# Fourier attention scores: a bit-trick seed and a cubic on ScalarE in place of VectorE's reciprocals

## The edit

ScalarE's near reciprocal gets another constant, and the division becomes a cubic in the scaled denominator: ScalarE makes `line` = LINE - den_f, and `bowl` = (den_f + BOWL)^2 + FLOOR in two passes; GpSimd multiplies num_f by line and that by bowl. VectorE's reciprocals and GpSimd's `den_pair` and `num_x` go. A constant factor GAIN enters the scale of the first square. GpSimd's score of the head before now stands ahead of the scaling of `den8`.

```diff
-NEAR_RECIP = float(0x7EF311C7)
+NEAR_RECIP = float(0x7EB50000)
+LINE, BOWL, FLOOR, GAIN = 1.0305907726287842, -0.5152953863143921, 0.2652903199195862, 14.196002006530762
...
-            def ratios(i):
-
-                pool.wait_ge(num_x_done, i + 1)
-                pool.wait_ge(rec_done, 2 * i + 2)
-                wait(pool, sq_done, i)
-                nc.gpsimd.tensor_tensor(ratio[:, :, :], num_x[:, :, :], rec_pair[:, :].unsqueeze(1).to_broadcast([P, 2, L]),
-                                        ALU.mult).then_inc(ratio_ready, 1)
+            def score(i):
+
+                pool.wait_ge(line_made, i + 1)
+                pool.wait_ge(num_f_done, i + 1)
+                nc.gpsimd.tensor_tensor(line, num_f, line, ALU.mult).then_inc(num_line_done, 1)
+                pool.wait_ge(num_line_done, i + 1)
+                pool.wait_ge(bowl_made, 2 * i + 2)
+                nc.gpsimd.tensor_tensor(bowl, line, bowl, ALU.mult).then_inc(ratio_ready, 1)
...
                 side(2 * i + 2)

+                if i:
+                    score(i - 1)
                 pool.wait_ge(scale_done, i + 1)
                 pool.wait_ge(den8_done, i + 1)
                 nc.gpsimd.tensor_tensor(den8, den8, scale_f, ALU.mult).then_inc(den_scaled, 1)
                 pool.wait_ge(den_scaled, i + 1)
-                fold(den_f[:, :, :], den8, L).then_inc(den_f_done, 1)
-                pool.wait_ge(den_f_done, i + 1)
-                if i:
-                    ratios(i - 1)
-                wait(pool, rec_done, 2 * i)
-                nc.gpsimd.tensor_tensor(den_pair[:, :], den_f[:, 0, :], den_f[:, 1, :], ALU.mult).then_inc(den_pair_done, 1)
+                fold(den_f, den8, L).then_inc(den_f_done, 1)
                 pool.wait_ge(num8_done, i + 1)
                 nc.gpsimd.tensor_tensor(num8, num8, scale_f, ALU.mult).then_inc(num_scaled, 1)
                 pool.wait_ge(num_scaled, i + 1)
-                fold(num_f[:, :, :], num8, L).then_inc(num_f_done, 1)
-                pool.wait_ge(num_f_done, i + 1)
-                nc.gpsimd.tensor_tensor(num_x[:, :, :], num_f[:, :, :], den_f[:, ::-1, :], ALU.mult).then_inc(num_x_done, 1)
+                fold(num_f, num8, L).then_inc(num_f_done, 1)
...
+            def make_bowl(i, part):
+
+                if part == 0:
+                    act.wait_ge(den_f_done, i + 1)
+                    wait(act, sq_done, i)
+                    nc.scalar.activation(bowl, den_f, ACT.Square, bias=cubic_col[:, 1:2]).then_inc(bowl_made, 1)
+                else:
+                    act.wait_ge(bowl_made, 2 * i + 1)
+                    nc.scalar.activation(bowl, bowl, ACT.Identity, bias=cubic_col[:, 2:3]).then_inc(bowl_made, 1)
+
+            def make_line(i):
+
+                act.wait_ge(den_f_done, i + 1)
+                wait(act, ratio_ready, i)
+                nc.scalar.activation(line, den_f, ACT.Identity, bias=cubic_col[:, 0:1], scale=-1.0).then_inc(line_made, 1)
...
                 if u % 2 == 1 and 0 <= u - 7 < 2 * NHEAD:
                     copy_av((u - 7) // 2)
+                if u % 2 == 0 and 0 <= u - 4 < 2 * NHEAD:
+                    make_line((u - 4) // 2)
+                    make_bowl((u - 4) // 2, 1)
                 side(u, 1)
                 if this:
                     sines(u, "nB")
...
                 if u % 2 == 1 and 0 <= u - 5 < 2 * NHEAD:
                     first_square((u - 5) // 2)
+                if u % 2 == 1 and 0 <= u - 3 < 2 * NHEAD:
+                    make_bowl((u - 3) // 2, 0)
                 side(u, 2)
...
-            def divide_one(n):
-
-                i, cols = n // 2, slice(n % 2 * P, (n % 2 + 1) * P)
-                dve.wait_ge(den_pair_done, i + 1)
-                wait(dve, ratio_ready, i)
-                nc.vector.reciprocal(rec_pair[:, cols], den_pair[:, cols]).then_inc(rec_done, 1)
...
                 if this:
                     times_den(u, "dC", taken["dB"])
-                if 3 <= u < NUNIT + 3:
-                    divide_one(u - 3)
```

More of the change, by code:

```diff
@@ L138, in build @@
         head = sb("head", [P, 4, 2, L])
-        num_f, den_f, num_x, ratio = (head[:, i] for i in range(4))
-        den_pair = sb("den_pair", [P, L])
-        rec_pair = sb("rec_pair", [P, L])
+        num_f, den_f, line, bowl = (head[:, i] for i in range(4))
+        cubic_col = sb("cubic_col", [P, 3])
         score2 = sb("score2", [P, 2, L])
@@ L206, in build @@
         den_scaled = sem("den_scaled"); num_scaled = sem("num_scaled"); den_f_done = sem("den_f_done")
-        den_pair_done = sem("den_pair_done"); num_x_done = sem("num_x_done")
-        num_f_done = sem("num_f_done"); rec_done = sem("rec_done")
+        bowl_made = sem("bowl_made"); line_made = sem("line_made"); num_line_done = sem("num_line_done")
+        num_f_done = sem("num_f_done")
         ratio_ready = sem("ratio_ready"); sq_done = sem("sq_done"); w4_ready = sem("w4_ready")
@@ L346, in _ @@
             nc.gpsimd.memset(recip_col[:, :], -NEAR_RECIP).then_inc(consts_set, 1)
+            nc.gpsimd.memset(cubic_col[:, 0:1], LINE).then_inc(consts_set, 1)
+            nc.gpsimd.memset(cubic_col[:, 1:2], BOWL).then_inc(consts_set, 1)
+            nc.gpsimd.memset(cubic_col[:, 2:3], FLOOR).then_inc(consts_set, 1)
             for j in range(NOP):
@@ L352, in _ @@
                            allow_small_or_imprecise_dtypes=True).then_inc(r_iota, 1)
-            pool.wait_ge(consts_set, 5)
+            pool.wait_ge(consts_set, 8)
             def layer_scale(k, b):
@@ L433, in quotient @@
                 wait(pool, scale_done, i)
+                wait(pool, den_f_done, i)
                 fold(den8, den[j], 2 * L).then_inc(den8_done, 1)
                 pool.wait_ge(taken["nC"], 2 * i + 2)
+                wait(pool, num_f_done, i)
                 fold(num8, num[j], 2 * L).then_inc(num8_done, 1)
                 side(2 * i + 2)
+                if i:
+                    score(i - 1)
                 pool.wait_ge(scale_done, i + 1)
@@ L475, in _ @@
                 if t == 3:
-                    ratios(NHEAD - 1)
+                    score(NHEAD - 1)
                 if 2 <= t < NSLOT - NUNIT:
@@ L494, in _ @@
             load(w_v_sb[:, :], w_v, s_w2, 1)
-            act.wait_ge(consts_set, 5)
+            act.wait_ge(consts_set, 8)
             act.wait_ge(s_rpow, 4)
@@ L672, in first_square @@
                 wait(act, w4_ready, i)
-                nc.scalar.activation(score2[:, :, :], ratio[:, :, :], ACT.Square, scale=r_pow[:, 3:4]).then_inc(sq_done, 1)
+                nc.scalar.activation(score2[:, :, :], bowl, ACT.Square, scale=r_pow[:, 3:4]).then_inc(sq_done, 1)
             def second_square(i):
@@ L786, in _ @@
                     dve.wait_ge(s_rpow, n)
-                nc.vector.tensor_tensor(r_pow[:, n:n + 1], a, a, ALU.mult).then_inc(s_rpow, 1)
+                nc.vector.scalar_tensor_tensor(r_pow[:, n:n + 1], a, GAIN if n == 3 else 1.0, a, ALU.mult,
+                                               ALU.mult).then_inc(s_rpow, 1)
             def tile(n):
```

## What the kernel has to compute

```python
diff = q[:, :, :, None, :] - k[:, :, None, :, :]
near0 = jnp.abs(diff) < 1e-08
safe = jnp.where(near0, jnp.float32(1.0), diff)
s = jnp.where(near0, R, jnp.sin(R * safe) / safe)
score = jnp.prod(s, axis=-1)          # over the 16 channels of a head
a4 = score ** 4
attn = a4 / (jnp.sum(a4, axis=-1, keepdims=True) + EPS)
out = jnp.einsum('bhqk,bhkd->bhqd', attn, v)
```

## Where the time went without the edit

| | before |
|---|---|
| time, median of 3 | 1491.84 us |
| profiled execution: its time, its span | 1493.49 us, 1491.7 us |
| busy, share of the span: VectorE (DVE) | 1209.6 us, 81% |
| GpSimd (POOL) | 1140.9 us, 76% |
| TensorE (PE) | 1072.2 us, 72% |
| ScalarE (ACT) | 1004.6 us, 67% |
| VectorE products `den` L956, x384 | 461.2 us, 1216 ns each |
| VectorE products `num` L949, x384 | 443.0 us, 1198 ns each |
| GpSimd `num_x` L454, x64 | 81.3 us, 1270 ns each |
| GpSimd `ratio` L426, x64 | 81.3 us, 1271 ns each |
| GpSimd `den_pair` L448, 600 to 856 us, x14 | 10.2 us, 729 ns each |
| GpSimd waiting for the scale ahead of L441 | 68.5 us |

### Its profile

The page is one execution under the profiler, slowest core; times in us unless marked ns, Lnnn a source line. Parts: engine busy times, 40 slices in busy tenths (PEclk is TensorE's granted clock), DMA queues, the critical chain, the costliest instruction groups (busy, mean ns, idle before and its releaser), DMA issues.

```text
span 1491.7 us, 17307 instructions
## 1 busy us (share of the span) xinstructions
PE 1072.2 (72%) x4820; PEld 516.8 (35%) x4820; DVE 1209.6 (81%) x1560; ACT 1004.6 (67%) x1499; POOL 1140.9 (76%) x925
## 2 busy tenths in 40 slices
PE   4565766666676667676767676666677699999998
PEld 3112322222232223222322232212222466666666
DVE  0799999989988998899889998998999556564343
ACT  2676777777777777787777777777767566554332
POOL 3399899998998899899989998999979946542000
PEclk9999999999999999999999999999999899999999
DMA  2400000000000000000000000000000000000000
GB/s 69 100 8 25 11 6 20 15 9 7 23 14 8 7 24 12 8 6 21 12 8 12 18 13 6 13 18 9 7 5 1 2 1 3 1 1 1 8 8 15
DMA packets 29077, 20.79 MB, mean 14 GB/s; under 512 B 6572, under 2 KB 25622, under 8 KB 28982
## 3 DMA queue, kind: packets, MB, share of 16 engines
q1 hardware_dynamic: 28406, 19.43, 4.8%
q10 hardware_dynamic: 576, 0.26, 0.1%
HBM read 12.33 MB, written 7.34 MB: 13 GB/s over the span
## 4 chain that ended last, share of the span: by engine, by line
PE 39%; DVE 27%; issue 20%; ACT 7%; POOL 6%; SPq 1%; DVEq 0%; DMA 0%; POOLq 0%; ACTq 0%
DVE num L949 17%; PE pair L1332 11%; DVE rec_pair L963 6%; PE pair L1494 4%; PE pair L1482 4%; PE pair L1344 4%; PE pair L1174 3%; ACT den L647 2%; DVE den L956 2%; PE pair L1304 2%; PE pair L1429 2%; PE pair L1388 2%; PE pair L1402 2%; ACT pair L660 2%; POOL eight L441 1%
## 5 line engine op out<-in xcount | busy, mean ns | idle before, releaser
L1332 PE MATMUL pair<-q_op,k_op 10*128 10x512 bf16 x2048 | 532.5, 603 | 381.7 <-DVE num L949 306.5
L956 DVE SCALAR_TENSOR_TENSOR den<-pair,den 128x1024 f32<-128x1024 f32 x384 | 461.2, 1216 | 59.3 <-PE pair L1332 56.6
L660 ACT ACTIVATE pair<-pair 128x1024 f32<-128x1024 f32 x384 | 381.9, 1006 | 143.2 <-PE pair L1332 142.1
L949 DVE SCALAR_TENSOR_TENSOR num<-pair,num 128x1024 f32<-128x1024 f32 x384 | 443.0, 1198 | 27.0 <-ACT pair L660 27.0
L1332 PEld LDWEIGHTS pair<-q_op,k_op 10*128 10x128 bf16 x2048 | 96.7, 100 | 742.6 <-DVE num L949 422.2
L647 ACT ACTIVATE den<-pair 128x1024 f32<-128x1024 f32 x128 | 131.1, 1024 | 125.0 <-PE pair L1332 125.0
L441 POOL TENSOR_TENSOR eight<-eight 128x1024 f32<-128x1024 f32 x64 | 150.3, 2349 | 68.7 <-ACT eight L666 68.5
L419 POOL TENSOR_TENSOR head<-eight 128x512 f32<-128x512 f32 x128 | 162.9, 1273 | 10.0
L419 POOL TENSOR_TENSOR eight<-den 128x1024 f32<-128x1024 f32 x64 | 150.9, 2358 | 9.4 <-DVE den L956 9.4
L419 POOL TENSOR_TENSOR eight<-num 128x1024 f32<-128x1024 f32 x64 | 154.4, 2412 | 1.8 <-DVE num L949 1.8
L450 POOL TENSOR_TENSOR eight<-eight 128x1024 f32<-128x1024 f32 x64 | 150.7, 2355 | 0.0
(11 more groups left out here) (203 smaller groups left out, 1475.7 us busy)
## 6 DMA issues: line engine op xcount, KB each, us to landing
k_op<-k_pieces SPq DMA_DIRECT2D x256, 12.0 KB
q_op<-q_pieces SPq DMA_DIRECT2D x256, 12.0 KB
q_pieces<-piece SPq DMA_DIRECT2D x48, 64.0 KB, 1.5
k_pieces<-piece SPq DMA_DIRECT2D x48, 64.0 KB, 1.6
xs<-in_x SPq DMA_DIRECT2D x16, 64.0 KB, 2.6
w_sb<-in_w SPq DMA_DIRECT2D x1, 1024.0 KB
out<-h SPq DMA_DIRECT2D x4, 256.0 KB, 2.3
q_op<-in_q_rows SPq DMA_DIRECT2D x16, 40.0 KB
```

The costliest lines, as they stand in the source:

```text
L660: nc.scalar.activation(a[:, :], a[:, :], ACT.Sin).then_inc(act_done[c], 1)
L949: nc.vector.scalar_tensor_tensor(n, pair[PAIR[c]][:, :], scale, n, ALU.mult, ALU.mult).then_inc(taken[c], 1)
L956: nc.vector.scalar_tensor_tensor(d, pair[PAIR[c]][:, :], 1.0, d, ALU.mult, ALU.mult).then_inc(taken[c], 1)
L1332: mm = nc.tensor.matmul(a[:, t * 512:(t + 1) * 512], k_op[j][r:r + ROWS, lane, par * P:(par + 1) * P], q_op[j][r:r + ROWS, :, lane, :], st ...
```

## Measured

About level: a run takes 0.22% less time than it did.

The changed kernel takes 1487.53 us (median of 13 runs, 1486.84 to 1489.29); the kernel before, over 13 runs beside them, 1490.15 us (1489.18 to 1493.92). The ratio is 0.9978, with a 95% interval of 0.9970 to 0.9987: faster by 2.6 us, where 22 were forecast.

A forecast was written before the change was run, and what follows sets the result against it. VectorE was taken to set the pace at 7.95 us per plain unit; the new ring's mean of 7.85 saved 0.1, side work 0.07: 0.17 x 128 = 22 us, giving 1469 us, with 1438 to 1500 at 8 in 10.

The forecast's parts named there:

- ScalarE would become the ring's longest part: Fourier stage: ScalarE gains three passes between its sines, some 2.1 us per head, while VectorE keeps some 7.0 us per unit.
- the ring: Fourier stage: VectorE's last product frees PSUM, TensorE refills, ScalarE runs its slot to the last sine, VectorE multiplies; mean 7.85 us.
- GpSimd's wait for the scale: GpSimd in the Fourier stage: asking for the scale later should hide this wait; no size given.
- the odd slot's ring, put at 7.4 us: Odd slots of the Fourier stage: 1.73 + 0.15 + 0.7 + 0.7 + 2.9 + 1.2 = 7.4 us.
- The even slot's ring, put at 8.3 us: Even slots: 1.73 + two new passes 1.3 + three sines 2.9 + near reciprocal 1.1 + product 1.2 = 8.3 us.
- The baseline, 7.95 us for every plain unit: Kernel before, Fourier stage: a unit without side work repeats after 7.95 us, with no gap in VectorE.
- Side work, put at a net gain of 0.07 us per unit: Fourier stage: VectorE's side work hides in new idle time, ScalarE's and table loads enter the ring; net 0.07 us per unit.
- The price of the reciprocals: VectorE in the Fourier stage: dropping the half reciprocals removes 0.94 us of work per unit.
- The tail does not change: The part of the kernel after the Fourier stage: its time was to stay the same.

## Afterwards

### Why the forecast of 22 us became 2.6

Time is counted here in slots. A slot runs from one unit's first sine to the next unit's, and 16 of them make a sequence. Within it ScalarE takes the first sine n0 and then the sines nB, nA and nC; even slots take the first unit of a head and odd slots the second. Plain slots have little side work.

**The main cause.** The change freed VectorE and gave nearly all of it back through one ScalarE pass that stands between two sines. Without its three new passes the changed kernel took 1440.0 us, 47.6 less; without only the first of them, the 0.72 us square of the denominator behind the sine nB, it took 1445.9 us, 41.7 less. Everything else in the change was worth 50 us against the kernel before (1490.1), and this pass alone takes 42 of them. The 50 us are not all the reciprocals': some 17 (2.37 us in seven sequences) are slot 8's, which stayed as short with the reciprocals put back. How the rest divides between the reciprocals and GpSimd's changed work was not tried.

**That ScalarE would become the ring's longest part: right, and shown.** The forecast followed the ring from VectorE's last product over TensorE's refill and ScalarE's slot back to VectorE. After the change VectorE waits 121.5 us for sines ahead of its `num` products (27.0 before), and moving one 0.71 us square from between two sines to ahead of them, with the same instructions, took 30.3 us off. GpSimd's wait for the scale shrank too, as forecast, from 68.5 to 19.3 us; instead it waits 88.1 us for VectorE's `num` products ahead of its fold of them, where it waited 1.8.

**The step that failed: the odd slot's ring, put at 7.4 us.** It measured 8.22 us in the plain odd slots 3 and 7, more than the 7.94 of before. The forecast added up 1.73 us from VectorE's last product to the end of the first sine, 0.15 of small work, 0.7 each for the square and the new pass, 2.9 for three sines and 1.2 for a product. The sum had two terms too small. Behind the first sine it counted 0.15 us of ScalarE's work, but the sine nB cannot start until TensorE has refilled dC and nB, 0.76 us after the first sine's end. And it ended the ring with a third sine and one product, where VectorE makes two products behind the sine nA, 2.36 us in place of 2.2. With the 0.09 us that ScalarE waits between the square and the pass, the terms read off one slot are 1.78 (first sine and refill) + 0.92 + 0.80 + 0.63 (sine nB, square, pass) + 1.04 (sine nA) + 2.36 + 0.70 (products, refill) = 8.23 us. The 7.4 us of the forecast is what these slots take without the pass (7.41 measured). The pass behind it cost 41.7 us, more than twice the 19 us by which the forecast missed; that it came no further off is luck, as other terms erred the other way (below). A sum over one engine's instructions in their order leaves out the moments when it waits for another.

**The even slot's ring, put at 8.3 us: near, for another reason.** Its terms add up to 8.23 us, which gives 8.2 and a forecast some 6 us further off. It measured 8.48 to 8.72 in plain slots. But its two passes, priced at 1.3 us, are almost free: with all three left out slots 2 and 6 stayed at 8.53 and 8.60, as ScalarE runs these two while TensorE multiplies with the values and refills. In slot 2 the sine nB starts 2.46 us after the first sine with them and 2.47 without. Only slots 14 and 10 got shorter, by 0.32 and 0.51 us.

**The baseline, 7.95 us for every plain unit: right for odd slots alone.** It was read off one slot; even plain slots (14, 2, 6 and 10) took 8.18 to 8.73 us before, and after the change they are 0.19 us longer on average.

**Side work, put at a net gain of 0.07 us per unit: wrong in kind.** Fifteen of 16 slots together got 2.2 us longer per sequence, and one got 2.37 us shorter, slot 8 (12.19 to 9.82), where VectorE clips 128x512 values. Before, on the timeline:

```profile
681.02 2.34 POOL L441 TENSOR_TENSOR eight<-eight 128x1024 f32<-128x1024 f32 x1 [0.63 <-ACT eight L666]
...
681.23 2.42 DVE L817 TENSOR_SCALAR prep<-prep 128x512 f32<-128x512 f32 x1
```

After:

```profile
679.40 1.27 POOL L433 TENSOR_TENSOR head<-head 128x512 f32<-128x512 f32 x1
...
680.38 0.57 DVE L842 TENSOR_SCALAR prep<-prep 128x512 f32<-128x512 f32 x1
...
681.38 2.35 POOL L451 TENSOR_TENSOR eight<-eight 128x1024 f32<-128x1024 f32 x1 [0.71 <-ACT eight L669]
```

Before, the clip started 0.21 us into GpSimd's product and ended 0.29 us after it. Counted from the slot's first sine (675.55 before, 675.91 after), GpSimd's long product starts at 5.47 us in both kernels; the clip starts at 5.68 before and at 4.47 after, and meets only the end of a shorter product. That the reciprocal of 0.94 us ahead of the clip is gone does not explain the gain: with the reciprocals put back into the changed kernel the clip starts at 5.33, still 0.13 us ahead of the long product, takes 0.36 us, and the slot stays at 9.82. It is earlier there than before because VectorE's instruction with two SBUF inputs at the slot's start ends at 2.27 us and not at 2.63, behind a GpSimd product that ends at 1.72 and not at 2.08. The Trainium skill states the rule (SBUF — State Buffer, "SBUF: two separate sides"): a VectorE instruction in a two-port mode, or with two SBUF inputs where the GpSimd one reads SBUF, and a GpSimd instruction lock each other out, and the one that starts first holds the ports for its whole length. The traces agree: the same clip took 2.42 us behind the start of the long product and 0.36 us ahead of it. With the clip left out of the kernel before, the slot fell by 2.01 us, so the wait was on its path. The clip's place in time, and not its work, is what the change altered here. The kernel without the clip gained only 2.8 us as a whole, since GpSimd came last three slots later (7.94 to 9.60 us there).

**The price of the reciprocals: not one number.** Put back into the changed kernel they cost 31.6 us, but left out of two slots in 16 only 5.7 us. Next to the passes they are free in a plain slot (8.22 us with and without, in slots 3 and 7); nearly all of the cost came in slots 5 and 6, which grew by 3.75 us together. Two reciprocals are 1.88 of them at most; the timelines show two small VectorE instructions shifted under a GpSimd product there (0.51 to 1.93 us and 0.45 to 2.01 us).

**"The tail does not change": wrong, though small.** The tail is what follows the stage of the Fourier scores. The stage itself, from first to last first-sine, is only 0.5 us shorter in the profiled executions, so most of the measured 2.6 us lies behind it. ScalarE's next copy into `at_t`, the input of the layer behind, comes 1.5 us sooner after the stage's last first sine. The rest is within a dip of the granted clock (0.56 for 10 us) that some executions of either kernel have there. With the reciprocals put back this copy comes 0.4 us later again (14.87 us after the sine, against 14.50); which instruction makes the rest of the hand-over shorter was not tried.

### What to carry to other kernels

When several engines form a ring, price a moved instruction by its place in it: 0.72 us between two sines cost 42 us, two passes of the same length ahead of them, where the engine waited for a refill anyway, cost 6 us together. Write the ring down slot by slot with its waits, for even and odd slots, and check that the sum gives the measured period of the kernel before in both kinds before trusting it for the change. Where VectorE has instructions that touch SBUF alone beside a busy GpSimd, read their durations at each place: here a start 0.4 us earlier took two away.

### What the runs showed of the hardware

- A VectorE instruction on SBUF alone can take as long as what is left of GpSimd's running one, however small it is: `tensor_scalar` of 128x16 took 0.17 us at its shortest and 1.93 at its longest, that of 128x512 0.36 and 2.42, a `tensor_tensor` of 128x128 0.23 and 2.15. It works the other way too: a GpSimd fold of 128x1024 that takes 2.36 us took 2.80 from 677.59 us in the kernel before, where a VectorE instruction with two SBUF inputs (675.90 to 678.18) ended 0.55 us behind the end of the fold ahead of it (677.63); that it waited for that fold and then held the next one is read from these times.
- The reciprocals do not take part: 128x128 on SBUF alone took 0.92 to 0.95 us in all four kernels that have them (0.94 us for one that started at 707.26 us in the kernel before, 0.41 us into a GpSimd product), with GpSimd busy 91% of the window from 500 to 900 us before and 85% in the changed kernel with them put back. The products with one operand in PSUM stayed at 1.15 to 1.23 us in every run.
- These collisions are as regular as the program: slot 8 is 12.19 us before and 9.82 after, within 0.01 us from the second sequence to the seventh, so they look like a fixed cost of an instruction until its timing is shifted.
